# Scores made a second time with keys on the rows, and all weights loaded at the start

## What was changed

The transposes of the probabilities go. After all heads of a batch have been scored and summed, the row extremes of the eight heads are turned once (`tr`), split into a high and a low part, and written by DMA as two more rows under the query stack; the key stack has two rows of -1 there. The scores are then made a second time with the operands exchanged (`st`), DVE adds a transposed mask to them (`tmask`), ACT takes the exponential straight into `probsT` (`expT`), and `mix` reads that. The first exponential keeps only its sums. The inverse sums are turned as eight rows (`tri`) and spread over the partitions by eight DMAs (`inv`) instead of `inverse`, `spread` and `sc`. The columns of Wq and Wk are reordered on the host side of the setup so that a stack part is one DMA where it was four. Weights get a staging place each (`stage` and `probsT`), their loads are all issued at the start, and their splits are moved into the first iteration. The side lane is now the first batch of the last pair. The lists of steps are written anew.

```diff
 # TensorE
                 if name == "score":
...
-                        if stacked(j):
-                            last = nc.tensor.matmul(scores, q_stack[:, r, c, n * P:(n + 1) * P],
-                                                    k_stack[:, r, c, :], start=True, stop=True)
-                            continue
...
+                    queries, keys = L.head_of(L.q_stack, h), L.head_of(L.k_stack, h)
+                    for n in range(C):
+                        last = nc.tensor.matmul(L.score_bank[h % 2][:, n * N:(n + 1) * N],
+                                                queries[0:STACK, n * P:(n + 1) * P], keys[0:STACK, :],
+                                                start=True, stop=True)
+                    last.then_inc(L.scored, 1)
+                if name == "tr":
+                    wait_ge(pe, L.masked, at(HEADS * C, HEADS * C - 1))
+                    wait_ge(pe, L.flip_masked, at(HEADS, -1))
+                    for n in range(C):
+                        last = nc.tensor.matmul(L.flip_bank[0:HEADS, n * P:(n + 1) * P],
+                                                L.stat[b][:, n, 0, :], ident[:],
+                                                is_transpose=True, start=True, stop=True)
+                    last.then_inc(L.tops_turned, 1)
...
+                if name == "st":
+                    if h == 0:
+                        pe.wait_ge(L.minus_set, 16 * (HEADS_PER_CHUNK if L is main else len(side.k_stack)))
+                        pe.wait_ge(L.tops_stacked, batch * (16 * TOPS * len(L.q_stack)))
+                    if h == 1:
+                        wait_ge(pe, L.masked, at(HEADS * C, HEADS * C - 1))
                     if h >= 2:
+                        wait_ge(pe, L.flip_masked, at(HEADS, h - 2))
+                    queries, keys = L.head_of(L.q_stack, h), L.head_of(L.k_stack, h)
+                    for n in range(C):
+                        last = nc.tensor.matmul(L.flip_bank_of(h)[:, n * N:(n + 1) * N],
+                                                keys[:, n * P:(n + 1) * P], queries,
+                                                start=True, stop=True)
+                    last.then_inc(L.flipped, 1)
-                if name in ("turn", "turn2"):
-                    n = 0 if name == "turn" else 1
-                    wait_ge(pe, L.probs_made, at(HEADS * C, h * C + n))
-                    for m in range(C):
-                        last = nc.tensor.matmul(
-                            L.turn_bank[:, m * N + n * P:m * N + (n + 1) * P],
-                            L.probs[:, h % 2, n, m * P:(m + 1) * P], ident[:],
-                            is_transpose=True, start=True, stop=True)
...
-                if name == "spread":
...
-                            last = nc.tensor.matmul(
-                                L.turn_bank[:, c * N + n * P:c * N + (n + 1) * P],
-                                L.inverse_wide[:, n, c * P:(c + 1) * P],
-                                ident[:], is_transpose=True, start=True, stop=True)
 # ScalarE
-                if name == "pT":
-                    act.wait_ge(L.probs_turned, head)
+                if name == "expT":
+                    act.wait_ge(L.flip_masked, head)
                     wait_ge(act, L.mixed, at(GROUPS, h // HEADS_PER_CHUNK - GROUPS))
-                    copy(flat(L.probsT[h]), L.turn_bank[:], L.probsT_made)
-                if name == "sc":
...
+                    nc.scalar.activation(flat(L.probsT[h]), L.neg_flipped[:, h % 2].rearrange("p c n -> p (c n)"),
+                                         ACT.Exp, scale=-1.0).then_inc(L.probsT_made, 1)
 # VectorE
+                if name == "tmask":
+                    dve.wait_ge(L.flipped, head)
+                    wait_ge(dve, L.probsT_made, at(HEADS, h - 2))
+                    nc.vector.tensor_tensor(L.neg_flipped[:, h % 2].rearrange("p c n -> p (c n)"),
+                                            L.flip_bank_of(h)[:], flat(maskT), ALU.add).then_inc(L.flip_masked, 1)
 # DMA
-                    for r in range(HEADS_PER_CHUNK):
-                        rows = slice(r * HEAD_DIM, (r + 1) * HEAD_DIM)
-                        sp.dma_start(dst[p * HEAD_DIM:(p + 1) * HEAD_DIM, r, :, :].bitcast(f32),
-                                     source[part == "lo"][rows, :, :].bitcast(f32)).then_inc(stacked, 16)
+                    for tile, heads in stacks:
+                        chunks = slice(heads[0] // HEADS_PER_CHUNK, heads[-1] // HEADS_PER_CHUNK + 1)
+                        sp.dma_start(tile[p * HEAD_DIM:(p + 1) * HEAD_DIM].bitcast(f32),
+                                     source[part == "lo"][:, chunks, :].bitcast(f32)).then_inc(stacked, 16)
+                    if name == "mx":
+                        sp.wait_ge(L.top_lo_made, at(1, 0))
+                        for m in range(TOPS):
+                            row = 0
+                            for tile, heads in L.q_stack:
+                                sp.dma_start(tile[STACK + m:STACK + m + 1].bitcast(f32),
+                                             L.top[m][row:row + len(heads), :].bitcast(f32)).then_inc(L.tops_stacked, 16)
+                                row += len(heads)
+                    if name == "inv":
+                        sp.wait_ge(L.inverse_rows_made, at(1, 0))
...
+                            sp.dma_start(L.spread_sb[g * HEAD_DIM:(g + 1) * HEAD_DIM, c, :],
+                                         L.inverse_rows[row:row + 1, :].unsqueeze(1).to_broadcast([1, HEAD_DIM, N]),
+                                         ).then_inc(L.inverse_spread, 16)
 # Lane: where a head's columns lie in a stack, and the two banks that the second scores use in turn
+            def head_of(self, stacks, h):
+                for tile, heads in stacks:
+                    if h in heads:
+                        at = heads.index(h)
+                        return tile[0:STACK + TOPS].rearrange("p r c n -> p (r c) n")[:, at, :]
+            def flip_bank_of(self, h):
+                return self.flip_bank if h % 2 == 0 else self.score_bank[1]
 # weights
-            for n, (src, _, chunks) in enumerate(all_weights):
-                if n >= 3:
-                    sp.wait_ge(lo_ready, 4 if n == order_of["u5"] else n - 2)
-                sp.dma_start(stage[n % 3][:, 0:chunks, :],
-                             src.rearrange("(c p) n -> p c n", p=P)).then_inc(stage_loaded[n % 3], 16)
+            for name in ("adjT", "w4"):
+                load_weight(name)
+            sp.dma_start(raw_bias[:], biases).then_inc(bias_loaded, 16)
+            for name in ("w3", "w5", "u5"):
+                load_weight(name)
```

More of the change, by code:

```diff
@@ L41 @@
 TENSOR_ORDER = in_order("""
[L42 to L51, removed]
@@ new lines @@
+    h_hi:00 oT_hi:10+2 h_hi:01 exp:00+1 exp2:00+1 exp:01+1 exp2:01+1 exp:02+1 exp2:02+1 a_hi:10 exp:03+1
+    exp2:03+1 a_hi:11 exp:04+1 exp2:04+1 exp:05+1 exp2:05+1 exp:06+1 r_tanh:10 exp2:06+1 rows_hi:00+1
+    r_tanh:11 rh_hi:10 exp:07+1 rh_hi:11 exp2:07+1 x1T_hi:10+1 rows:00+1 z_tanh:10 z_tanh:11 expT:00+1
+    expT:01+1 cand:10 expT:02+1 expT:03+1 expT:04+1 expT:05+1 cand:11 expT:06+1 expT:07+1 hT_hi:10
+    k_hi:10+1 hT_hi:11 q_hi:10+1 h_hi:10 h_hi:11 a_hi:20 a_hi:21 oT_hi:00+1 x_hi:00 x_hi:01 exp:10+1
@@ L91 @@
[L91 to L95, removed]
@@ new lines @@
+    expT:12+1 expT:13+1 k_hi:00 expT:14+1 expT:15+1 expT:16+1 k_hi:10 expT:17+1 exp2:17+1 q_hi:10
+    rows:10+1 exp:00 exp2:00 exp:01 exp2:01 exp:02 exp2:02 exp:03 exp2:03 exp:04 exp2:04 exp:10 exp2:10
+    exp:05 exp2:05 exp:11 exp2:11 exp:12 exp2:12 exp:13 exp2:13 rows_hi:00 oT_hi:10+1 exp:14 exp2:14
+    exp:15 exp2:15 exp:06 exp2:06 exp:16 exp2:16 exp:07 exp2:07 rows_hi:10 exp:17 exp2:17 rows:00
+    expT:00 expT:01 expT:02 expT:03 expT:04 expT:05 expT:10 expT:06 expT:11 rows:10 expT:07 expT:12
@@ L253, in __init__, with row_of @@
                     signal("var2_made"), signal("rstd2_made"), signal("out_made"))
+            def head_of(self, stacks, h):
[3 more added lines that the diff above has]
+                        return tile[0:STACK + TOPS].rearrange("p r c n -> p (r c) n")[:, at, :]
+            def row_of(self, h):
+                return [of for _, heads in self.q_stack for of in heads].index(h)
+            def flip_bank_of(self, h):
+                return self.flip_bank if h % 2 == 0 else self.score_bank[1]
         def half(t, n):
@@ L259, in four, with one_chunk, all_heads, heads_of @@
             return t[:].rearrange("p c n -> p (c n)").rearrange("p (a c n) -> p a c n", a=2, c=C)
+        def one_chunk(t):
+            return t[:].rearrange("p c n -> p (c n)").rearrange("p (r c n) -> p r c n", c=1, n=N)
+        def all_heads():
+            return [c * HEADS_PER_CHUNK + r for r in range(HEADS_PER_CHUNK) for c in range(C)]
+        def heads_of(c):
+            return [c * HEADS_PER_CHUNK + r for r in range(HEADS_PER_CHUNK)]
         main = Lane("")
```

(158 more changed lines are left out.)

334 lines of the change are left out of this document (176 added, 158 removed).

## The computation

```python
for _ in range(3):                                   # gated graph network, x is 32 x 256 x 256
    a_in  = jnp.einsum('nm,bmd->bnd', adj, h)        # a_out is the same: both use adj
    av = jnp.concatenate([a_in, a_out], axis=-1)
    z  = sigmoid(av @ w3.T + w3_b + h @ u3.T + u3_b)
    r  = sigmoid(av @ w4.T + w4_b + h @ u3.T + u3_b)
    hv = tanh(av @ w5.T + w5_b + (r * h) @ u5.T + u5_b)
    h  = (1.0 - z) * h + z * hv
x = layernorm(x + h)
q, k, v = [(x @ W + b).reshape(b, n, 8, 32) for W, b in ...]     # 8 heads of 32
scores = einsum('bqhd,bkhd->bhqk', q, k) / sqrt(32) + (1.0 - adj) * -1e9
attn   = softmax(scores, axis=-1)
x = layernorm(x + einsum('bhqk,bkhd->bqhd', attn, v).reshape(b, n, d) @ Wo + bo)
```

## Where the time went without the edit

| quantity | value |
|---|---|
| median of 3 runs | 1380.23 us (1379.83 to 1380.88) |
| the profiled execution: time, span | 1381.32 us, 1379.5 us |
| mean granted clock of TensorE | 0.991 |
| PE, PE weight loads | 1335.2 us (97%), 1134.0 us (82%) |
| DVE, ACT, POOL | 910.2 us (66%), 898.7 us (65%), 410.5 us (30%) |
| share of PE in the chain that ended last | 91% |
| DMA | 77.82 MB, mean 56 GB/s |

### Profiler output for the unedited kernel

How to read it: one execution, slowest core, us unless ns; L and a number is a source line. 1 busy time by engine, 2 the same in 40 slices (tenths; PEclk the granted TensorE clock), 3 DMA queues, 4 the chain that set the end, 5 groups by cost and what they waited for, 6 DMA issues and landing times.

```text
span 1379.5 us, 28308 instructions
## 1 busy us (share of the span) xinstructions
PE 1335.2 (97%) x8832; PEld 1134.0 (82%) x8832; DVE 910.2 (66%) x2485; ACT 898.7 (65%) x2183; POOL 410.5 (30%) x390
## 2 busy tenths in 40 slices
PE   4879999999999999999999999999999999999987
PEld 3668888888888888888888888888888888888876
DVE  3445666667576676766667676666866666776678
ACT  3437757677675776757667675776767667775766
POOL 1324222422232234223322332233224322332221
PEclk9999999999999999999999999999999999999999
DMA  4012232121322212232121323212132221223200
GB/s 137 2 40 74 48 85 54 28 73 40 84 53 62 58 30 71 52 84 53 38 67 32 84 53 82 47 30 71 44 84 53 46 68 29 78 53 84 53 8 24
DMA packets 66850, 77.82 MB, mean 56 GB/s; under 512 B 14336, under 2 KB 43776, under 8 KB 66816
## 3 DMA queue, kind: packets, MB, share of 16 engines
q1 hardware_dynamic: 66816, 77.39, 21.9%
HBM read 21.77 MB, written 8.39 MB: 22 GB/s over the span
## 4 chain that ended last, share of the span: by engine, by line
PE 91%; DVE 1%; issue 1%; ACT 0%; POOLq 0%; POOL 0%; DVEq 0%; ACTq 0%
PE gate_bank L436 55%; PE turn_bank L589 8%; PE score_bank L436 6%; PE mix_bank L605 4%; PE score_bank L571 4%; PE turn_bank L436 3%; PE mix_bank L436 3%; PE gate_bank L506 3%; PE score_bank L524 1%; PE turn_bank L619 1%; PE gate_bank L575 0%; PE score_bank L575 0%; PE gate_bank L589 0%; DVE stage L924 0%; DVE hT L845 0%
## 5 line engine op out<-in xcount | busy, mean ns | idle before, releaser
L1006 POOL TENSOR_TENSOR rhT_lo<-rhT,rhT_hi 128x512 fp32r<-128x512 f32 x96 | 122.9, 1295 | 701.0 <-ACT rhT_hi L650 700.7
L734 ACT ACTIVATE stage<-stage,neg_max 128x256 f32<-128x256 f32 x496 | 246.4, 500 | 68.2 <-DVE neg_max L924 68.2
L436 PE MATMUL gate_bank<-aT_hi,w_hi 128*128 128x512 f32 x576 | 234.7, 408 | 10.1 <-ACT aT_hi L650 7.4
L924 DVE CUSTOM_DVE_ANT_0 stage<-score_bank,mask 128x256 f32<-128x256 f32 x496 | 189.0, 421 | 82.9 <-PE score_bank L571 53.3
L436 PE MATMUL gate_bank<-aT_hi,w_lo 128*128 128x512 f32 x576 | 228.8, 397 | 0.0
L436 PE MATMUL gate_bank<-aT_lo,w_hi 128*128 128x512 f32 x576 | 179.1, 397 | 0.0
L650 ACT ACTIVATE probsT<-turn_bank 128x512 f32<-128x512 f32 x248 | 147.4, 594 | 29.3 <-PE turn_bank L589 23.3
L589 PE MATMUL turn_bank<-ident,stage 128*128 128x128 f32 x992 | 156.5, 275 | 4.2 <-ACT probsT L650 4.2
L589 PEld LDWEIGHTS turn_bank<-ident,stage 128*128 128x128 f32 x992 | 118.0, 141 | 28.0 <-issue 9.2
L436 PEld LDWEIGHTS gate_bank<-aT_hi,w_hi 128*128 128x128 f32 x576 | 109.2, 190 | 33.8 <-ACT aT_hi L650 8.2
L838 DVE SCALAR_TENSOR_TENSOR move<-z_tanh,gate_bank 128x512 f32<-128x512 f32 x96 | 65.9, 687 | 106.0 <-ACT gate_bank L698 105.9
(11 more groups left out here) (194 smaller groups left out, 3216.0 us busy)
## 6 DMA issues: line engine op xcount, KB each, us to landing
k_stack<-kT_hi SPq DMA_DIRECT2D x240, 64.0 KB, 2.0
q_stack<-qT_hi SPq DMA_DIRECT2D x240, 64.0 KB, 2.0
xT_in<-xT SPq DMA_DIRECT2D x34, 256.0 KB, 3.5
x_in<-x SPq DMA_DIRECT2D x34, 256.0 KB, 3.7
out<-y SPq DMA_DIRECT2D x32, 256.0 KB, 2.3
k_stack<-kT_lo SPq DMA_DIRECT2D x120, 64.0 KB, 2.0
q_stack<-qT_lo SPq DMA_DIRECT2D x120, 64.0 KB, 2.0
stage<-w4T SPq DMA_DIRECT2D x1, 512.0 KB, 6.8
```

The source lines that it names most:

```text
L436: last = nc.tensor.matmul(psum, left_at(left[l], c), right_at(right[r], c), start=(start and n == 0), stop=(stop and n == wanted[-1]), ski ...
L734: nc.scalar.activation(L.probs[:, h % 2, n, :], L.neg_scores[:, h % 2, n, :], ACT.Exp, scale=-1.0, bias=neg_max[b][:, h, n:n + 1], accum_o ...
L924: nc.vector.tensor_tensor_reduce(out=L.neg_scores[:, h % 2, n, :], in0=L.score_bank[h % 2][:, n * N:(n + 1) * N], in1=mask[:, n, :], scale ...
L1006: nc.gpsimd.tensor_tensor(rhT_lo[:, c, :], rhT[:, c, :], rhT_hi[:, c, :].bitcast(f32), ALU.subtract).then_inc(rh_lo_made, 1)
```

## A guess before measuring

The prediction took TensorE to bound the loop (busy 838.28 of 840 us) and summed 1380 - 72 (TensorE saving) + 10 (loop waits) - 8 (start) + 7 (tail) = 1317 us, with a range of 1287 to 1350.

## On the chip

Slower: a run takes 13.8% more time than it did.

The kernel became slower: 1570.57 us (1568.27 to 1573.08) against 1380.08 us, a ratio of 1.138 with a 95% interval of 1.136 to 1.140. The profiled execution took 1570.21 us, its span is 1568.4 us, and the mean granted clock of TensorE fell from 0.991 to 0.925.

A forecast was written before the change was run, and what follows sets the result against it.

The forecast's parts named there:

- I charge 10 us for waits in the loop: Loop: an order so full will not keep TensorE at 99.8% busy, so waits add 10 us.
- The saving on TensorE: Loop: four transposes a head replaced by two matmuls, 0.24 us a head or 62 us over 256 heads; 72 taken.
- a larger bound: Chain's end: four transposes in 0.59 us against products at 0.12 us each, saving 0.35 us a head, 90 us.
- VectorE as the limit: Loop: VectorE, bound in order to gates and both score sets, makes 82 us an iteration, 1405 us; any slowdown had 0.09.
- the 86% foretold: Loop: VectorE's busy share, up from 68%, with one addition a head at 0.69 us, 11 us more an iteration.
- The start: First 40 us: TensorE is idle 18.7 us, and the earlier loads give back some 8 us.
- The tail: End: two lanes do attention alone, with a round of extremes through a DMA and more on VectorE; 7 us lost.

## Review

### Why the prediction was wrong

**The main cause** of the 190 us is the copies that build the stacks of q and k: they now land after TensorE has run out of other work. A batch's six copies of 256 KB take 14.4 to 14.8 us from the first issue to the last landing, TensorE's new list holds only about 10 us of other work between the q and k products and the first score, so TensorE stands 4.6 us twice in an iteration and then runs at 1.2 GHz for some 6 us. With the same copies sent, in the twelve of the sixteen pairs that run in a loop, to 128 partitions of an unused tile instead of 32 partitions of the stacks, they land in 2.4 us each, no wait for a copy is left there, the clock is 1.00, an iteration falls from 94.9 to 80.4 us, and the kernel from 1570.57 to 1397.57 us. The order of the list has its share: with the copies as they are and the first scores moved later, the kernel took 1507.18 us.

**The step that failed** is "I charge 10 us for waits in the loop". The prediction gave the 10 us to an order of steps that is very full, and watched the engines; the chain of copies it left out, at no cost and without a reason, though that chain lies between the q and k products and the scores in both kernels. The wait alone is 9.1 us in each iteration, and the half clock after it another 5.4 us. Over the twelve looped rounds that is 174 us, and sending the copies elsewhere in those rounds gave back 173.0 us; 10 us had been charged for the whole kernel. In the kernel before the 24 small copies of a batch took 17 to 18 us and cost nothing: for one batch the list put 18 us of work behind the later product, for the other 14.6 us, and there q's first copies were under way before that product began. The list that was rewritten around the new steps did not keep that distance. With 24 small copies in the new list the kernel took 1658.79 us.

**The saving on TensorE** was mis-sized. The prediction priced the four transposes that go at 0.63 us a head and the two matmuls that come at 0.39 us, 62 us over the whole kernel, and took 72, between this and a larger bound. Those prices divide a group's busy time by its count, and busy time includes tails that the next instruction overlaps. What a group takes from TensorE is start to next start. TensorE's instructions in order of time (start, us, what), before:

```profile
706.67 0.40 PE L571 MATMUL score_bank<-k_stack,q_stack 96*128 96x256 f32 x2
706.91 0.60 PE L589 MATMUL turn_bank<-ident,stage 128*128 128x128 f32 x4
707.35 0.60 PE L524 MATMUL score_bank<-ident,x 128*128 128x128 f32 x4
```

and after:

```profile
743.62 0.40 PE L701 MATMUL flip_bank<-q_stack,k_stack 98*128 98x256 f32 x2
743.85 0.40 PE L542 MATMUL gate_bank<-aT_hi,w_hi 128*128 128x512 f32 x1
```

Four transposes take 0.44 us here and two second scores 0.23 us. Summed start to start over four iterations, the transposes of the probabilities take 6.15 us an iteration in the kernel before, and the second scores 4.51 us with the copies into 128 partitions: 1.6 us saved, 26 us over 16 iterations where 72 had been forecast. With the copies out of the way, TensorE's busy time is 316.0 against 328.1 us in four iterations, 3.0 us less for one; 1.2 us of it comes back as short waits for VectorE, and what is left is 1.8 us an iteration, 82.2 to 80.4. (The 80 us that the prediction took for an iteration before was a count of scores cut by the edges of its stretch.)

**VectorE as the limit**, which the prediction called the strongest way to a slower kernel (82 us an iteration, 1405 us), named the right side and the wrong cause. VectorE did get the load that was forecast, 82% with the copies into 128 partitions (264.55 of 321.65 us) against the 86% foretold, and TensorE is busy 98% there.

**The start** was right in kind and larger: up to the first turn of x1 (the transposes with which a pair's attention begins) it is 15.2 us shorter, where 8 had been forecast for the first 40 us. There TensorE's idle time falls from 18.7 to 10.1 us, so 8.6 us; the rest comes later in the first iteration. TensorE's first product begins at 7.0 us instead of 11.6 us.

**The tail** was too small: 25 us instead of 7. The prediction charged it to a round of extremes through a DMA and to VectorE. The trace shows the stack copies there too: those of the two lanes and the two rows of -1 are issued one behind the other from 1500.58 to 1513.64 us, and the last lands at 1526.10 us. The chain that ended last runs through nothing else in that stretch (start, us, what):

```profile
1500.58 0.62 SPq L456
...
1513.08 12.98 DMA q_stack<-qT_lo
1526.10 0.81 PE score_bank L669 x2
```

In these 25.5 us TensorE is busy for 13.5, and its clock over the last 74 us is 0.68. How many of the 25 us the copies cost no run shows.

**What was left with fast copies in the loop.** With the copies of the looped pairs into 128 partitions, the turns of x1 stand here (count, shortest, median and longest, first and last start):

```profile
L632 PE MATMUL score_bank<-ident,x x124: 270/272/421, 80.5 to 1325.6; 128*128 128x128 f32 x124
L632 PE MATMUL gate_bank<-ident,x x4: 421/421/447, 1322.8 to 1323.4; 128*128 128x128 f32 x4
```

The start gives 14.6 us (95.1 to 80.5), the tail costs 24 us, and the loop costs 7 us: twelve rounds give back 22 us, and the three that still have the slow copies cost 28 us more than before. Together that is 1397.57 us, 17 us above the kernel before. What fast copies everywhere would give was not run. An estimate from these figures: with three more rounds like the twelve, 34 us less, 1364 us; without any of the tail's 24 us as well, 1340 us. By this estimate 1317 us is not reached either way, because the saving on TensorE is too small; but whether the time would lie under the forecast's upper end of 1350 us hangs on the tail and stays open.

### What to carry to other kernels

When a change rewrites the order of work, list every DMA that lies between two steps of the limiting engine, with its time from issue to landing, and count the work that the new order leaves in between. Price work on a pipelined engine from start to next start in order of time, not by busy time over count. A copy that folds 128 partitions into 32 should be timed as such before anything is planned around it.

### What the runs showed of the hardware

- A copy of 256 KB in SBUF landed in 2.4 us into 128 partitions and in 5.6 to 11.0 us into 32, the later ones of six standing behind the earlier. The 16 DMA engines were shown busy throughout (share 1.06) at 127 GB/s, while the first 20 us of the same kernel show 250 GB/s at a share of 0.77, so a full DMA share does not mean a high rate.
- A stop of TensorE of about 5 us was followed by 6.6 us at a granted clock of 0.52. With 9.1 us of stops an iteration, the slower clock added another 5.4 us; it appears as busy time, which is why TensorE's busy time rose (1335.2 to 1368.1 us) while its matmuls fell from 8832 to 8256.
- SP needs about 0.62 us for each DMA that it issues in a row: 24 copies took some 15 us to issue, so that many small copies were paced by SP, and the six large ones by their destination.
